# Graph convolution: the sums' eviction moved from ScalarE to VectorE, and three more groups of rows fetched by ScalarE

### What is the reference?

```python
h = jnp.maximum(_layernorm(x, axis=-1), 0.0)
# inside, for node_input = h:
h = relu(edge_length_embedded @ W_fc1 * (1.0 / sqrt(N_BASIS))) * RELU_GAIN
w = h @ W_fc2 * (1.0 / sqrt(N_RADIAL))             # 192 weights per edge
l0, l1 = _fctp_scalar_attr(x0, x1, a, W_l1_0, W_l1_1)
y0 = l0[edge_src]; y1 = l1[edge_src]               # the gather, 160 channels
m0 = w0 * y0 * e0
m1 = (w1 * y0)[:, :, None] * e1[:, None, :]
m2 = (w2 * e0)[:, :, None] * y1
m3 = w3 * einsum('eud,ed->eu', y1, e1) * INV_SQRT3
s_k = segment_sum(m_k, edge_dst) * inv             # k = 0..3
...                                                # s_k through W_l2, plus si
x = x + result
```

### What was edited?

VectorE, not ACT, copies the sums of group g - 1 from PSUM to E, between the products of the first and the second pair of group g, with the same two waits (the sums done, the store of three groups before landed); the last group's copy stands at the end. ACT's stream loses the copy. The groups whose rows ACT fetches are 13 instead of 10, placed evenly and at least four groups away from those that are fetched or computed otherwise: groups 58, 117, 175, 234, 292, 351, 409, 468, 522, 581, 643, 702, 760 instead of 82, 157, 231, 306, 372, 446, 520, 594, 668, 742.

```diff
@@ -13,7 +13,7 @@
 NRAW = 21
 NROW = 9
 RB = 16
-NACT = 10
+NACT = 13
 RA = 16
 
 
@@ -54,6 +54,15 @@
     return [(free[i * len(free) // n], free[i * len(free) // n] + 6) for i in range(n)]
 
 
+def apart(wanted, taken, ng):
+
+    out = []
+    for g in wanted:
+        near = sorted(range(max(g - 12, 12), min(g + 13, ng - 1)), key=lambda h: (abs(h - g), h))
+        out += [h for h in near if all(abs(h - k) >= 4 for k in list(taken) + out)][:1]
+    return out
+
+
 def single(n_nodes, n_edges):
 
     nt, ng = plan(n_nodes, n_edges)
@@ -67,10 +76,8 @@
 
     nt, ng = plan(n_nodes, n_edges)
     raw = [g for k, g in raws(n_nodes, n_edges)]
-    taken = set(raw) | set(single(n_nodes, n_edges))
-    n = min(NACT, len(raw))
-    some = [raw[(2 * i + 1) * len(raw) // (2 * n)] + 9 for i in range(n)] if n else []
-    return [g for g in some if g < ng - 1 and g not in taken]
+    taken = raw + single(n_nodes, n_edges)
+    return apart([(2 * i + 2) * (ng - 16) // (2 * NACT + 1) for i in range(NACT)], taken, ng) if raw else []
 
 
 def build(nc, a, n_nodes, n_edges):
@@ -948,12 +955,6 @@
                 AC.wait_ge(s_h, g // 2 + 1)
                 AC.activation(hs[:, g % 4, :], bank[g % 2][0:100, 0:GE], ACT.Relu, scale=REL).then_inc(s_hs, 1)
 
-            def evac_sum(g):
-                AC.wait_ge(s_o, g + 1)
-                if g >= 3:
-                    AC.wait_ge(s_out[(g - 3) % 2], 16 * ((g - 3) // 2 + 1))
-                AC.activation(E[:, g % 3, :], bank[5 + g % 2][:, 0:2 * C], ACT.Copy).then_inc(s_e, 1)
-
             def raw_root(r):
                 AC.wait_ge(s_rv, r + 1)
                 AC.activation(rtq[:, 1, :], rtq[:, 0, :], ACT.Sqrt).then_inc(s_rq, 1)
@@ -1025,7 +1026,6 @@
             for g in range(4):
                 relu(g)
             for g in range(NG):
-                evac_sum(g)
                 if g % 2:
                     relu(g + 3)
                     relu(g + 4)
@@ -1069,6 +1069,12 @@
                                 e4[:, c % 2, gg, :, :].unsqueeze(2).to_broadcast([128, G, WIN, 4]),
                                 ALU.mult).then_inc(s_S, 1)
 
+            def evac_sum(g):
+                V.wait_ge(s_o, g + 1)
+                if g >= 3:
+                    V.wait_ge(s_out[(g - 3) % 2], 16 * ((g - 3) // 2 + 1))
+                V.tensor_copy(E[:, g % 3, :], bank[5 + g % 2][:, 0:2 * C]).then_inc(s_e, 1)
+
             def weigh(g, u):
                 nt = len(tiles(g, u))
                 w = three[slot(g, u)][:, 0:192 * nt].rearrange("p (t c) -> p t c", t=nt)
@@ -1136,12 +1142,15 @@
                     else:
                         V.wait_ge(s_y[g % NB][u], fetched(g, u))
                     weigh(g, u)
+                    if u == 0 and g:
+                        evac_sum(g - 1)
                 for j in at(g, 6):
                     residual(j, True)
                 for r in raw_at(g, -2):
                     raw_stats(r)
                 for r in raw_at(g, 0):
                     raw_deviations(r)
+            evac_sum(NG - 1)
 
 
             def radial(p):
```

### What did one profiled run look like?

How to read it: one execution, slowest core, us unless ns; L and a number is a source line. 1 busy time by engine, 2 the same in 40 slices (tenths; PEclk the granted TensorE clock), 3 DMA queues, 4 the chain that set the end, 5 groups by cost and what they waited for, 6 DMA issues and landing times.

```text
span 5398.4 us, 77504 instructions
## 1 busy us (share of the span) xinstructions
PE 3824.9 (71%) x17464; PEld 2255.1 (42%) x17464; DVE 2001.8 (37%) x7426; ACT 1070.6 (20%) x2487; POOL 2975.7 (55%) x3151
## 2 busy tenths in 40 slices
PE   4676777667777776677667777776767777777777
PEld 3344444334444444344344444444444444444444
DVE  5233333333333333333333333333333333333433
ACT  3111211111211112122111212221121111112222
POOL 5555555555555555555555555555555555555554
PEclk8667776777767777777776776777777677777777
DMA  7343433344434434334334343433343434344444
GB/s 228 108 110 96 109 101 103 98 108 106 111 103 108 106 103 105 102 100 110 101 102 109 102 111 101 110 101 103 100 105 99 105 97 106 102 110 110 108 112 106
DMA packets 736220, 582.35 MB, mean 108 GB/s; under 512 B 399802, under 2 KB 659918, under 8 KB 735374
## 3 DMA queue, kind: packets, MB, share of 16 engines
q1 hardware_dynamic: 571872, 309.23, 20.4%
q0 software_dynamic: 151056, 258.05, 19.7%
q10 hardware_dynamic: 12830, 10.05, 0.7%
HBM read 421.90 MB, written 155.04 MB: 107 GB/s over the span
## 4 chain that ended last, share of the span: by engine, by line
PE 29%; another core or an unknown queue 27%; issue 16%; ACTq 10%; DVE 9%; SPq 4%; ACT 3%; DMA 1%; DVEq 0%
PE bank L1165 11%; ACTq L1014 8%; PE bank L664 6%; PE bank L1178 5%; DVE R L1086 4%; PE bank L1155 3%; DVE R L1083 3%; PE bank L707 2%; SPq L903 2%; ACTq L1011 2%; ACT hs L949 1%; ACT E L955 1%; DVE ZD L649 1%; DMA s_tiles<-E 0%
## 5 line engine op out<-in xcount | busy, mean ns | idle before, releaser
L845 POOL DMA_INDIRECT R<-l_table,src x3063 | 2894.7, 945 | 2314.9 <-DVE R L1086 1497.2
L1165 PE MATMUL bank<-w,hs 100*128 100x192 f32 x6446 | 1687.1, 414 | 715.3 <-DVE R L1086 366.8
L1165 PEld LDWEIGHTS bank<-w,hs 100*128 100x128 f32 x6446 | 1402.6, 247 | 1131.0 <-issue 769.1
L1083 DVE TENSOR_TENSOR R<-bank,R 128x256 f32<-128x256 f32 x1574 | 659.4, 419 | 2970.3 <-remote 2052.5
L955 ACT ACTIVATE E<-bank 128x320 f32<-128x320 f32 x806 | 352.2, 437 | 3122.2 <-remote 1376.9
L1086 DVE TENSOR_TENSOR R<-bank,R 128x192 f32<-128x192 f32 x3148 | 961.9, 347 | 0.0
L1178 PE MATMUL bank<-R 128*32 128x320 f32 x6448 | 766.6, 553 | 51.9 <-issue 35.6
L664 PE MATMUL bank<-ZD 128*128 128x448 f32 x776 | 480.3, 783 | 208.1 <-issue 191.5
L1155 PE MATMUL bank<-ea,w1s 10*100 10x512 f32 x1612 | 564.0, 782 | 0.8 <-ACT hs L949 0.8
L949 ACT ACTIVATE hs<-bank 100x512 f32<-100x512 f32 x806 | 436.0, 594 | 562.5 <-remote 370.0
L707 PE MATMUL bank<-pw,zt 128*128 128x160 f32 (+1 forms) x970 | 258.3, 442 | 268.3 <-ACT zt L701 150.1
(11 more groups left out here) (113 smaller groups left out, 988.3 us busy)
## 6 DMA issues: line engine op xcount, KB each, us to landing
s_tiles<-E SPq DMA_DIRECT2D x806, 160.0 KB
lone_act<-l_table ACTq DMA_DIRECT2D x5120, 0.6 KB
R<-l_table,src POOLq DMA_INDIRECT x3063
psc<-l_table SPq DMA_DIRECT2D x2560, 0.6 KB
ea<-in_ea_p SPq DMA_DIRECT2D x403, 96.0 KB
ZD<-s_tiles SPq DMA_DIRECT2D x392, 96.0 KB, 2.2
H<-l_table SPq DMA_DIRECT2D x2048, 0.6 KB
ZD<-s_tiles SPq DMA_DIRECT2D x97, 320.0 KB
```

What stands on the lines that cost most here:

```text
L845: PL.indirect_dma_start(out=Y[:, g % NB, t, :], out_offset=None, in_=T, in_offset=bass.IndirectOffsetOnAxis(ap=src[:, k:k + 1], axis=0),). ...
L1083: V.tensor_tensor(p[:, :, :, 0:64], w[:, :, 0:128].rearrange("p t (s c) -> p t s c", s=2), y[:, :, 0:64].unsqueeze(2).to_broadcast([128, n ...
L1165: m = PE.matmul(b[:, o * 192:(o + 1) * 192], hs[:, g % 4, t * 128:(t + 1) * 128], w2[:, :], start=True, stop=True, skip_group_check=True)
```

### What were the times without the change?

| quantity | before |
|---|---|
| median of three runs | 5403.17 us |
| profiled execution's own time | 5402.28 us |
| its span | 5398.4 us |
| mean granted TensorE clock | 0.727 |
| busy: PE / DVE / ACT / POOL | 71% / 37% / 20% / 55% |
| HBM traffic over the span | 107 GB/s |

### What was predicted before the run?

The prediction took a loop with gaps, not one full engine, as the bound. It summed 5,403 - 300 (ACT) + 100 (VectorE) + 65 (rows) - 15 (gathers) = 5,253 us and predicted 5,255 us, range 5,080 to 5,450.

### What happened to the run time?

The edit cost 0.78% of the run time.

The changed kernel took 5429.82 us in the median of ten runs (5419.54 to 5457.17); the kernel before, run beside it, 5389.82 us (5369.89 to 5413.73). The ratio is 1.0078, 95% interval 1.0055 to 1.0101: slower by 0.8%, some 40 us, where faster by 150 us was forecast. The profiled execution has a span of 5405.8 us at a mean granted clock of 0.717 (before: 5398.4 and 0.727). The kernel before was run again beside every experiment; its median was 5,319 us beside the first four experiments and 5,397 us beside the last two, so only ratios are compared across them.

A forecast was written before the change was run, and what follows sets the result against it.

The forecast's parts named there:

- -300, +100 and +50: Forecast terms in us: 300 won on ACT, 100 returned by VectorE's copies, 65 returned by rows less 15 from gathers.
- Half of the 594 us of ACT's chain is won: 300 us.: ACT's row fetches, register loads and eviction held about 594 us of chain; moving the eviction would win half, 300 us.
- The faster pace after ACT's last row fetch shows what ACT's work costs: up to 0.57 us a group, 430 us.: After 4,995 us groups took 5.88 us instead of 6.45, so ACT's work costs some 430 us over the kernel.
- VectorE's added 400 us return 100 on the path.: 806 evictions on VectorE add some 400 us; a quarter, as the chain holds of VectorE's time, returns: 100 us.
- 1,536 more rows cost 65 us, twelve gathers fewer give 15.: Three more ACT groups return 65 us, halved since ACT has slack; twelve fewer GpSimd gathers give 15 us.
- The bound is a loop with gaps, not one full engine.: Whole kernel: PE busy 71%, 27% of the chain given to transfers of unnamed queue, GpSimd and VectorE idling on waits.
- The strongest way to the other side: VectorE waits between its products; half of 400 us on the path, 100 won on ACT: 5,553 us; slower 0.20.

The follow-up runs named there:

- the first four experiments: Only the eviction moved, 1.001; only 13 ACT groups, 1.0146 (both against the kernel before); changed kernel copying 8 columns, 1.0019; changed kernel with two gathers per group, 3867.11 us.
- the last two: The kernel before with ten ACT-fetched groups at even places, ratio 0.9983; the kernel before with no ACT-fetched groups, ratio 0.9705.

### Why was the prediction wrong?

The main cause of the measured loss is the number of rows that ACT fetches; what the eviction's move won was far too small to pay for them. Going from 10 to 13 such groups, alone, made the kernel 1.46% slower (+74 us); ten groups at even places were no slower (ratio 0.9983); with none at all the kernel took 5,240 us instead of 5,397. The eviction moved to VectorE, alone, gave a ratio of 1.001. Together they gave 1.0078: with 13 groups the eviction's move takes back about half of what the rows cost. In terms of the forecast, where -300, +100 and +50 were added up, the runs give about -64 for taking the eviction off ACT, +31 for most of the copy on VectorE and +74 for the rows, the gathers saved counted in (differences between four kernels, so they add up to the measured 40 by their nature).

**"Half of the 594 us of ACT's chain is won: 300 us."** This step failed, and it alone turned the sign. The forecast took ACT's 1,377 us of remote wait before the eviction for a wait that the eviction causes. It was the place in ACT's stream where ACT met a late completion of TensorE: without the eviction ACT waits 1,386 us, remote, before the relu. With the eviction alone moved, and ten groups on ACT, nothing was won on balance (5,322 us against 5,319). With 13 groups, and a copy of only 8 of 320 columns left for VectorE, the kernel took 5,329 us, against 5,393 with the eviction on ACT: 64 us won where 300 were forecast. The row fetches were in the same 594 us, and the change did not remove them; it added 30%. Leaving all of them out is what won 157 us.

**"The faster pace after ACT's last row fetch shows what ACT's work costs: up to 0.57 us a group, 430 us."** The observation was a window of 34 groups near the end. Measured over the whole kernel, ACT's fetches cost 157 / 806 = 0.2 us a group, net of the gathers that they save, and the eviction at most 64 / 806 = 0.08 us. A short stretch was scaled to the whole: in other windows of 400 us of the same trace the count runs from 59 to 63 groups.

**"VectorE's added 400 us return 100 on the path."** Measured at about 31 us (14 to 48) for 262 us of VectorE's time, found with a copy of 8 columns in place of 320: an eighth, not a quarter. Most of the copy filled time in which VectorE waited anyway; its remote wait before the first product fell from 2,052 to 1,407 us.

**"1,536 more rows cost 65 us, twelve gathers fewer give 15."** The net of 50 was of the right size: 74 us with the eviction on ACT, some 37 us (0.0078 - 0.001 = 0.0068 of 5,390) with it on VectorE. The forecast had halved the cost of the rows "since ACT has slack", and the 37 against 74 speaks for that.

**"The bound is a loop with gaps, not one full engine."** Right, but the loop was not named, and VectorE's 2,052 us before its first product were read as waits for transfers. They are waits for the weight product's semaphore, all 292 of them (2,065 us, with the groups fetched row by row counted in), and 250 of these (1,808 us) end 2.3 to 3.6 us after the start of the last gather of a run. The loop runs through GpSimd: eight gathers, 1.25 us apart, about 2.9 us after the start of the last until VectorE goes on, then VectorE's products, which free the buffers for the next eight; 12.9 us for two groups, 6.4 each. With two gathers per group in place of four the kernel took 3,867 us (one run), part of it by a granted clock of 0.868 in place of 0.717. VectorE's and ACT's work lies for the most part inside this loop's waits, which fits that some 350 us of copies could move from one to the other at no gain. The strongest way to the other side, half of VectorE's added time on the path, did not come about either. The range reached up to 5,450 us on its account, so it held the measured 5,430, but the slowdown came another way: the rows cost what was forecast or a little more, and the gain on ACT was missing.

Two things stay open. One is why TensorE's results come late while gathers run. The data of the gather is not waited for; whether it is its issue, its descriptors or its transfers was not tried apart. The other is how a row fetch costs time: that the relu and the eviction stand behind it in ACT's stream is the likely way, as the eviction's wait on ACT's own issue was 443 us with no row fetches, 1,052 with 5,120 and 2,112 with 6,656. But the rows' transfers were never kept while their issue was taken off ACT.

### What carries over to other kernels?

An engine's long remote wait before an instruction says where it stood, not that moving the instruction frees it: ask which instruction behind it will inherit the wait. Before shifting more small transfers to an engine's queue, run the kernel once with none of them; here ten groups of 512 single-row fetches cost 157 us net, though each was issued in 0.23 us on an engine called 20% busy. That share leaves issuing out: with their register loads and moves the fetches held ACT's instruction stream for 2,036 us of the 5,398. The Trainium skill's main page, "Trainium Kernel Development and Optimization", section "Key Constraints", says that the queues of SyncE, ScalarE and GpSimd run on the same 16 DMA engines and that issuing from several of them saves only issue time. No run here tested the sharing. What the runs add is that the issue time is not free when compute stands behind it in the same stream: the eviction on ACT waited 1,052 us on it with ten groups, 443 with none.

### What did the runs show of the hardware?

While GpSimd issues gathers back to back, TensorE's completions come late. In the trace of before, 303 runs of eight gathers lie between 300 and 5,100 us. Of the recorded semaphore increments of the weight product, none fell 4.0 to 9.0 us after the start of such a run, and 246 fell between 11.5 and 12.0 us, where the last gather (start 8.75 us into the run) had landed by about 11.1 us. It is not without exception: in the kernel after, 18 increments fell in the empty stretch, and 204 between 11.5 and 12.0 us. In one run of gathers of that kernel SyncE slows down too: from 2785.9 to 2795.4 us it got through 15 instructions, 0.63 us each, and then through ten in 1.65 us. That it does so in every run of gathers is not shown.

A gather of 128 rows of 640 bytes keeps GpSimd 0.945 us and its last packet lands 2.3 us after its start (median of 3,047 in the trace of before). The page "Perfetto Trace Analysis" of the Trainium skill, section "DMA Instruction — SWDGE (GPSIMD)", says that the profile ends such an instruction when its descriptors are written, not when the data has moved; the two numbers agree with that.
